# The query and key product of attention moved one slot later in a batch's schedule

### What does this kernel compute?

```python
x = x + 0.5 * ffn(layernorm(x))
x = x + attn(layernorm(x))
x = x + 0.5 * ffn(layernorm(x))

def attn(x):                                   # per batch of 1024 tokens
    xn = (x - mu) / sqrt(var + EPS) * ln_scale + ln_bias
    hid = silu(xn @ W_hidden + b_hidden)       # 128 -> 512
    v, gate = hid[..., :256], hid[..., 256:]
    qk = silu(xn @ W_qk + b_qk)                # 128 -> 128
    q, k = qk * os_weight[0] + os_bias[0], qk * os_weight[1] + os_bias[1]
    attn = square(relu(q @ k.T / n))
    return ((attn @ v) * gate) @ W_out + b_out

def ffn(x):                                    # 8 experts, top 2, and a shared one
    h = silu((x @ w1 + b1) * (x @ w3 + b3))    # per expert, 176 wide
    return weighted top-2 sum of (h @ w2 + b2) + shared expert
```

### What does the change do?

Two numbers of the table of attention's slots: the product of queries and keys goes from slot -8 to -7, and ScalarE's activation of its result from -7 to -6. On PE the product then stands behind the second half of value 4 and ahead of `project0`; before, it stood between score 5 and the first half of value 4. All 8 batches are touched; for batch 0 the slots lie in the stage of the experts.

```diff
-ATT = dict(stats=-22, rstd=-18, root=-17, norm0=-14, norm1=-13, turn0=-12, split0=-11, turn1=-10, split1=-9, qk=-8,
-           silu_qk=-7, make_q0=-5, make_k0=-5, v0=-4, low_q0=-4, low_k0=-4, silu_v0=-3, split_v0=-3, make_k1=-3, gate0=-2,
+ATT = dict(stats=-22, rstd=-18, root=-17, norm0=-14, norm1=-13, turn0=-12, split0=-11, turn1=-10, split1=-9, qk=-7,
+           silu_qk=-6, make_q0=-5, make_k0=-5, v0=-4, low_q0=-4, low_k0=-4, silu_v0=-3, split_v0=-3, make_k1=-3, gate0=-2,
```

### What does the profiler show before the change?

One profiled execution on the slowest core, in us unless ns is written; L12 is line 12 of the kernel. 1 busy time (PEld: TensorE's weight loads), 2 busy tenths in 40 slices (PEclk: granted clock), 3 DMA queues, 4 the chain that ended last, 5 costly groups with the idle time before them and its releaser, 6 DMA issues.

```text
span 1121.7 us, 20999 instructions
## 1 busy us (share of the span) xinstructions
PE 959.5 (86%) x6008; PEld 856.3 (76%) x6008; DVE 799.8 (71%) x2461; ACT 643.4 (57%) x1219; POOL 545.2 (49%) x552
## 2 busy tenths in 40 slices
PE   2756579989999899999999999999998988799940
PEld 1546468989998777877878787878878888799940
DVE  5887888665578677798887878786667765455853
ACT  4222146546776678576767676867455555477720
POOL 1177655540277437760505050505052677777772
PEclk9877799999999999999999999999899999899985
DMA  9311233234455211110101010101212333433765
GB/s 373 123 47 53 88 89 105 93 118 135 125 166 147 74 43 45 50 38 3 38 3 37 1 39 1 39 1 39 58 44 58 84 92 87 126 111 109 235 200 188
DMA packets 65150, 98.24 MB, mean 88 GB/s; under 512 B 14000, under 2 KB 48432, under 8 KB 64368
## 3 DMA queue, kind: packets, MB, share of 16 engines
q1 hardware_dynamic: 47760, 61.34, 17.7%
q0 software_dynamic: 17280, 35.56, 10.1%
HBM read 51.36 MB, written 49.48 MB: 90 GB/s over the span
## 4 chain that ended last, share of the span: by engine, by line
PE 64%; DVE 17%; issue 7%; ACT 5%; POOL 3%; DMA 2%; SPq 2%; POOLq 0%; DVEq 0%; ACTq 0%
PE accs L509 4%; PE rp L509 4%; PE rp L623 4%; PE accs L511 4%; PE accs L510 4%; PE rp L510 4%; PE rp L511 4%; PE rp L625 4%; PE rp L624 4%; PE m L515 3%; PE rp L567 3%; PE rp L568 3%; PE rp L613 3%; POOL ys L1388 3%; PE accs L641 3%
## 5 line engine op out<-in xcount | busy, mean ns | idle before, releaser
L1364 POOL DMA_INDIRECT xs<-xn,idx x256 | 259.2, 1013 | 378.8 <-DVE idx L1111 278.0
L1409 POOL DMA_INDIRECT yg<-ys,row x128 | 131.7, 1029 | 113.2 <-DMA ys<-yo 66.9
L1388 POOL DMA_INDIRECT ys<-v_lf,ids x156 | 150.9, 967 | 65.1 <-issue 43.6
L1215 DVE TENSOR_TENSOR es_l<-rp,es_h 128x256 fp32r<-128x256 f32 x156 | 65.9, 422 | 119.3 <-ACT u L817 118.9
L898 ACT ACTIVATE ua<-rp 128x1024 f32<-128x1024 f32 x64 | 65.5, 1024 | 119.6 <-PE rp L511 118.6
L623 PE MATMUL rp<-wb,es_h 128*128 x312 | 115.3, 369 | 9.4 <-issue 7.7
L808 ACT ACTIVATE es_h<-rp 128x256 fp32r<-128x256 f32 x156 | 59.6, 383 | 107.5 <-PE rp L625 101.8
L509 PE MATMUL accs<-a_h,v_h 128*128 128x512 f32 x256 | 105.6, 413 | 6.4 <-DVE gate L1324 4.5
L511 PE MATMUL accs<-a_l,v_h 128*128 128x512 f32 x256 | 102.7, 401 | 0.0
L510 PE MATMUL accs<-a_h,v_l 128*128 128x512 f32 x256 | 102.4, 400 | 0.0
L625 PE MATMUL rp<-wb,es_h 128*128 x312 | 101.9, 327 | 0.0
(11 more groups left out here) (211 smaller groups left out, 2848.5 us busy)
## 6 DMA issues: line engine op xcount, KB each, us to landing
xld<-xs SPq DMA_DIRECT2D x78, 130.0 KB
xld<-xs SPq DMA_DIRECT2D x78, 128.0 KB
ys<-yo SPq DMA_DIRECT2D x78, 128.0 KB, 2.1
yz<-ys SPq DMA_DIRECT2D x32, 256.0 KB, 4.3
X<-x SPq DMA_DIRECT2D x8, 512.0 KB, 16.6
xs<-xn,idx POOLq DMA_INDIRECT x256
out<-X SPq DMA_DIRECT2D x16, 256.0 KB, 3.1
ys<-v_lf,ids POOLq DMA_INDIRECT x156, 2.5
```

The lines of the kernel that those rows point to most:

```text
L1364: gp.indirect_dma_start(out=xs[g.k], out_offset=at, in_=xn_tile(i, t, g.width), in_offset=None)\
L1388: gp.indirect_dma_start(out=ys[TILES[f][m][0].k], out_offset=at, in_=tile(leaving(m), k), in_offset=None)\
L1409: gp.indirect_dma_start(out=yg[:, at % 4, q, j, :], out_offset=None, in_=ys[g.k], in_offset=place)\
```

### How fast was the old version?

| | before |
|---|---|
| median of 3 runs | 1124.31 us (1121.58 to 1124.97) |
| the profiled execution: its own time, its span | 1123.53 us, 1121.7 us |
| PE busy | 959.5 us (86%) |
| VectorE busy | 799.8 us (71%) |
| ScalarE busy | 643.4 us (57%) |
| GpSimd busy | 545.2 us (49%) |
| PE in the attention stage, 320 to 760 us | 422.8 of 440 us |
| mean granted TensorE clock there | 0.99 of full speed |

### What was expected?

TensorE was taken to bound the kernel; six products at 1.2 us and one at 1.5 us made 8.7 us, the eighth zero. The forecast was 1132.5 us, 8 in 10 between 1127 and 1136.

### Faster or slower?

The edit cost 1.0% of the run time.

| | before | after |
|---|---|---|
| median of 6 runs | 1124.28 us (1121.58 to 1128.98) | 1135.82 us (1131.13 to 1137.22) |
| the profiled execution: its own time, its span | 1123.53, 1121.7 us | 1135.26, 1133.4 us |
| busy: PE, VectorE, ScalarE | 959.5, 799.8, 643.4 us | 959.6, 800.3, 644.4 us |

The ratio is 1.0101 (95% interval 1.0081 to 1.012): slower by about 11.5 us, while the engines' busy times stay within 1 us. PE's time outside its busy time went from 162.2 us of the span to 173.8 us, so taken as a whole the loss is waiting. First a window of a later batch in the changed kernel, in the columns of the earlier trace rows: PE is busy for 52.15 of 54 us, not 53.34.

The account below looks back on a forecast made before the run.

Parts of the forecast that it names:

- TensorE sets the pace, and a gap isn't paid back.: In a batch's 54 us TensorE is busy for 53.3; any gap opened there and not paid back lengthens the kernel.
- The product comes off a wait of 0.62 us and leaves a longer one, 1.2 us per batch, 1.5 us where the combine runs as well.: On TensorE ahead of value 4: six batches lose 1.2 us each and one 1.5 us, together 8.7 us.
- The eighth product, among the experts, costs zero.: The one product not under another batch's attention but among the experts: its move was put at zero.
- The later activation costs nothing, as ScalarE has time to spare.: ScalarE's activation of the product, one slot later: no cost, as ScalarE has some 15 us to spare per batch.
- VectorE's queue might shift so that the gating comes by the end of score 5 and the kernel wins.: Strongest opposite case, behind score 5: seven batches win 0.62 us each, 1120 us; chance of faster by over 0.3%: 0.06.

### Why was the prediction right?

The main cause, by number: one slot earlier, the product of queries and keys filled PE's wait for VectorE's gating of the accumulators; moved, it leaves that wait empty. The wait lies between score 5, behind which the product stood, and value 4, which writes the accumulators that the gating frees. PE's waiting there grew from 5.4 to 14.3 us over seven batches, 8.9 of the measured 11.5 us (1124.28 to 1135.82 us). With the product issued behind value 4's first half and every stage kept in its slot, the kernel was 0.72% slower; with seven of the eight products moved it was 0.81% slower; and with the gating put earlier on VectorE, the wait of 1.84 us behind score 5 disappeared although the product stayed late.

Point by point:

- "TensorE sets the pace, and a gap isn't paid back." Right. From the gating that the product used to cover to the next one, half a batch later, the changed kernel fell behind by 1.2 us in five of seven batches, and by 3.0 and 2.7 us in the two where the clock fell as well. In the other halves its distance stayed within 0.03 us, but for two in which the kernel before had run at the lower clock for longer and 1.6 us came back each time.
- "The product comes off a wait of 0.62 us and leaves a longer one, 1.2 us per batch, 1.5 us where the combine runs as well." Right in mechanism and size: six batches lost 1.2 us each and one lost 1.6 us. The sum was put at 8.7 us and measured as 8.9 us. The 1.2 us had been read in one slot and taken for six. In the first two of the six other operations stand ahead of the gating, so nothing read had covered them; there too it starts 0.2 and 0.4 us behind score 5, and the waits grew by 1.24 and 1.25 us.
- "The eighth product, among the experts, costs zero." Wrong in the traces, unresolved in the time. The waits around it went from 3.2 us (0.98 + 1.08 + 1.10) to 4.0 us (1.21 + 0.36 + 2.45), the granted clock then averaged 0.72 from 385 to 391 us, where it had been 1.00, and a wait further on shrank from 0.57 to 0.17 us. So about 0.5 us are waits, and the rest of the loss goes with the lower clock. From 366 to 420 us the kernel lost 1.8 to 2.0 us in each of four traces with this batch moved, and nothing with it put back. With only that batch moved, the whole time changed by 0.02% (−0.15% to +0.19%).
- "The later activation costs nothing, as ScalarE has time to spare." Right under attention, wrong among the experts. There the activation frees a bank that a tile waits for, and moved alone it cost 0.37% (0.19% to 0.55%). In the full change the product moves along with it, its own wait of 0.98 us falls away, and the tile waits 1.21 us for the activation instead of 2.12 us.
- "VectorE's queue might shift so that the gating comes by the end of score 5 and the kernel wins." It did not shift: the gating started 0.4 us behind score 5 in both kernels (584.39 and 590.48). VectorE works its queue in order, and in five of the seven slots the shared expert's 1.22 us operation stands ahead of the gating. At 588.67 us in the changed kernel the accumulators were finished, and VectorE still stood idle for 0.65 us, until 589.33, for that operation's input from ScalarE. The Trainium skill, in Perfetto Trace Analysis, section "Tensor Engine Instruction (MATMUL, LD_WEIGHTS)", calls VectorE strictly FIFO; the traces agree, as the gating moved ahead of score 5's end only once that operation was put behind it.

How well the total came out is in part luck. The prediction's own sum gives 1124.3 + 8.7 = 1133.0 us, and it has no term for the 0.5 us by which the forecast of 1132.5 us is lower. The measured 1135.82 us is 3.3 us above the forecast and 0.2 us inside the stated range; the same kernel, run again, had a median of 1131.69 us, with single runs from 1129.0 to 1139.9 us. It is the seven waits that bear the sum out, not the median.

In the two profiled executions the difference is 11.7 us, 2.8 us beyond the seven waits. About 1.9 us of it is the eighth product's step. Another 0.25 us stood there ahead of that product, the clock, which fell at other places than before, gave back about as much, and 0.9 us came behind the last gating, under the experts, with a cause that stays open. In the slot with the wait of 3.51 us, PE ran slow for about 3.4 us soon after; these are the windows behind value 4's start in that slot, of the changed kernel and of the kernel before, with the granted clock third from the end:

```profile
533.50:538.00 4.50, 4.50 (x19) 3.73 (x19) 3.69 (x20) 0.00 (x0) 3.40 (x4) 0.62 0.13 44
```

```profile
530.50:535.00 4.50, 4.50 (x30) 3.96 (x29) 4.09 (x20) 0.33 (x1) 3.54 (x4) 1.00 0.14 46
```

That added about 1.35 us: the kernel fell behind by 2.96 us from this gating to the next, of which 1.61 us are wait. A second fall, at 650 us, added 1.5 us. Two that the kernel before had, near 449 and 789 us, were missing or shorter and gave back 1.6 us each. In the attention stage the clock's part nearly cancelled.

### What carries over to other kernels?

Where an engine is busy nearly all the time (here 53.3 of 54 us), its order is a packing of fillers into other engines' latencies. Before moving an operation, read from the timeline when the next instruction's last input is ready: only the part of the filler that lies inside that wait is lost, and here it was 1.2 of 1.48 us per batch. If the filler has to go, look at what stands ahead of the awaited result in the other engine's queue. Judge slack per stage: an activation that is free under attention held up a tile among the experts, because it was also what released the bank.

### What did the runs show of the hardware that was not expected?

The granted clock did not follow the length of a single wait. In the first trace of the changed kernel PE waited 1.85 us for the gating until 649.62, and then ran largely at half the clock, 1.2 GHz. In the second trace of the same kernel it waited 1.85 us at the same place, until 646.21, and kept full clock. The windows of 4 us behind the two waits hold 11 matmuls and 24:

```profile
649.70:653.70 4.00, 4.00 (x11) 3.14 (x12) 3.56 (x26) 2.11 (x3) 2.35 (x3) 0.57 0.10 32
```

```profile
646.30:650.30 4.00, 4.00 (x24) 3.46 (x24) 3.56 (x26) 2.11 (x3) 2.37 (x3) 1.00 0.10 33
```

The kernel before and the changed kernel differ in the same way at a wait that they share. In the kernel before, PE waited 1.83 us for the gating at 447 us, and a little later ran at the lower level:

```profile
448.60:451.30 2.70, 2.70 (x8) 2.13 (x7) 2.63 (x7) 0.00 (x0) 2.38 (x2) 0.50 0.18 49
```

In the second trace of the changed kernel the same wait, 1.81 us at 448.67, was followed by full clock:

```profile
448.70:452.70 4.00, 4.00 (x23) 3.48 (x24) 3.93 (x7) 1.07 (x2) 3.39 (x3) 1.00 0.17 49
```

The wait of 3.5 us was followed by the lower level in all four traces that had it. A wait of 2.4 us among the experts was followed by it in the four traces with batch 0's product and activation moved (0.57 or 0.58 over the 4 us behind it), but not in the one where the activation alone had moved (2.43 us, then 1.00). The Trainium skill, in TensorE: Matmul & The Clock Gate, section "HAM oscillation — how this bites in real kernels", describes idle gaps between bursts of matmuls, there waits for DMA, as what brings the clock down. The four waits of 3.5 us agree; the first pair above shows that with a shorter gap the same kernel can go either way, which made 1.5 us of difference between its two traces. Other falls of the clock in attention moved a trace by 1.35 to 1.6 us each.
